# A longer lag between scores and turned exponentials, with mixing products, best-expert sweep and row norms in other quarters of a step

## The edit

The transposes of the exponentials come one quarter later (two tiles behind the scores in place of one), and so do the products with the values and the divisions behind them; the buffer of values has four turns in place of two. The fourth mixing product moves from VectorE's last quarter to ScalarE's second, and the seventh from ScalarE's third quarter to its fourth, behind the exponential. The sweep for the best expert (`chosen`) moves from the second quarter to the first, the row norms' sums (`row_stats`) from the second to the third, and two of the four normalizations (`norm`) from the fourth to the second. The rest follows from that: scratch places in the banks, two semaphores for the key biases apart from the values, and the order of two sets of transposes at the end of a step. The lines below are cut to the core.

```diff
-        vb = sb("vb", [P, 2, 2 * T, HP, 2 * VW])
+        vb = sb("vb", [P, 4, 2 * T, HP, 2 * VW])
...
-                    after(b_va, g + 1)
-                    after(b_vv, g + 1)
+                    after(b_cfa, g + 1)
+                    after(b_cfv, g + 1)
...
-                    s, tt = (S2, t - 1) if t else (S3, T - 1)
+                    s, tt = (S2, t - 2) if t > 1 else (S3, t + 2)
...
-                    if t in (2, 3) and runs(0):
-                        norm(u, par % 2, (2 * t - 4, 2 * t - 3))
+                    if t == 2 and runs(0):
+                        norm(u, par % 2, (2, 3))
                     if runs(S2):
...
-                    if t in (1, 2) and runs(S1):
-                        for h in ((5, 6), (7,))[t - 1]:
+                    if t > 0 and runs(S1):
+                        for h in ((4,), (5, 6), (7,))[t - 1]:
                             ins = nc.scalar.activation(kmix[:, k1, h, :], kt[:, k1, :], ACT.Copy, scale=mix_sb[:, h:h + 1])
-                        if t == 2:
+                        if t == 3:
                             ins.then_inc(b_kma, 1)
+                    if t == 1 and runs(0):
+                        norm(u, par % 2, (0, 1))
+                    if t == 3 and runs(0):
+                        norm_turned(u, par % 2)
                     if t == 3 and runs(S3):
...
                         nc.scalar.activation(ctxt[:, :], bank[2][:, :], ACT.Copy).then_inc(c_ct, 1)
-                    if t == 3 and runs(0):
-                        norm_turned(u, par % 2)
...
-                    s, tt = (S2, t - 1) if t else (S3, T - 1)
+                    s, tt = (S2, t - 2) if t > 1 else (S3, t + 2)
...
-                    s, tt = (S2, t - 2) if t > 1 else (S3, t + 2)
+                    s, tt = (S2, 0) if t == 3 else (S3, t + 1)
...
+                    if t == 3 and runs(0):
+                        need(pe, b_va, g1 + 1)
+                        turn_norm(g0, k0)
                     if t == 3 and runs(S3):
...
-                    if t == 3 and runs(0):
-                        need(pe, b_va, g1 + 1)
-                        turn_norm(g0, k0)
...
                         v_.tensor_reduce(mx[:, t % 2, :], sc, X, ALU.max).then_inc(b_mx, 1)
-                        if t == 3 and runs(S1):
-                            mix(4, last=True)
...
                         for h in (1, 2, 3):
-                            mix(h, last=False)
-                    s, tt = (S2, t - 2) if t > 1 else (S3, t + 2)
+                            mix(h, last=h == 3)
+                    s, tt = (S2, 0) if t == 3 else (S3, t + 1)
...
-                    if t == 1:
-                        chosen(1)
+                    if t == 0:
+                        chosen(1, 2)
...
                         v_.reciprocal(rden[:, tt % 2, :, :], cp[:, :, :, DH]).then_inc(b_rd, 1)
-                    if t == 1:
-                        chosen(2)
+                    if t == 0:
+                        chosen(3, 4, 5, 6, 7, 8)
+                    if t == 2:
+                        routed(2, 3)
                         row_stats(0)
-                        chosen(3)
+                        routed(4)
                         row_stats(2)
-                        chosen(4, 5, 6, 7, 8)
-                    if t == 2:
-                        routed(2, 3, 4)
```

More of the change, by code:

```diff
@@ L207, in build @@
         b_q = sem("b_q"); b_qt = sem("b_qt"); b_k = sem("b_k"); b_kt = sem("b_kt")
-        b_kmv = sem("b_kmv"); b_kma = sem("b_kma"); b_v = sem("b_v"); b_va = sem("b_va"); b_vv = sem("b_vv")
+        b_kmv = sem("b_kmv"); b_kma = sem("b_kma"); b_cfa = sem("b_cfa"); b_cfv = sem("b_cfv"); b_v = sem("b_v"); b_va = sem("b_va"); b_vv = sem("b_vv")
         b_sc = sem("b_sc"); b_mx = sem("b_mx"); b_sub = sem("b_sub"); b_exp = sem("b_exp"); b_ptr = sem("b_ptr")
@@ L655, in body2 @@
                         need(act, b_v, 2 * g1 + 2)
-                        need(act, b_pv, T * (g1 - 1))
+                        need(act, b_pv, T * (g1 - 3))
                         need(act, b_cbs, 4 * g1)
@@ L659, in body2 @@
                         src = bank[3][:, 0:2 * VX].rearrange("p (t w) -> p t w", t=2)
-                        nc.scalar.activation(cbf[:, 0:2, :], src[:, :, D:VX], ACT.Copy)
+                        nc.scalar.activation(cbf[:, 0:2, :], src[:, :, D:VX], ACT.Copy).then_inc(b_cfa, 1)
                         for q in range(2):
                             for odd in range(2):
-                                ins = nc.scalar.activation(v_to(k1, 0, q, odd), v_from(src, q, odd), ACT.Copy)
+                                ins = nc.scalar.activation(v_to((par - S1) % 4, 0, q, odd), v_from(src, q, odd), ACT.Copy)
                         ins.then_inc(b_va, 1)
@@ L878, in body2 @@
                             need(pe, b_cn, T * NG)
+                            need(pe, c_z, ARGMAX * (g5 + 1))
                             need(pe, c_rt, ROUTE * (g5 - 1) + 4)
@@ L889, in body2 @@
                     if runs(s):
-                        g, k = u - s, (par - s) % 2
+                        g, k = u - s, (par - s) % 4
                         need(pe, b_pt, n + 1)
@@ L897, in body2 @@
                             for q in range(2):
-                                ins = mm(bank[tt % 2][q * SEQ:(q + 1) * SEQ, hp * 2 * VW:(hp + 1) * 2 * VW],
+                                ins = mm(bank[t % 2][q * SEQ:(q + 1) * SEQ, hp * 2 * VW:(hp + 1) * 2 * VW],
                                          pt[:, tt % 2, hp, q * SEQ:(q + 1) * SEQ], vb[:, k, 2 * tt + q, hp, :],
@@ L1043, in _ @@
             at = [bank[0][:, c0 + i * T * E:c0 + (i + 1) * T * E].rearrange("p (t e) -> p t e", t=T) for i in range(2)]
[L1044 to L1047, removed]
+            c1 = c0 + 2 * T * E
+            c2 = c1 + T * (E + 1)
+            zc = bank[0][:, c1:c2].rearrange("p (t e) -> p t e", t=T)
+            zm = bank[0][:, c2:c2 + T * E].rearrange("p (t e) -> p t e", t=T)
+            r4 = [bank[i // 2][:, c2 + T * E + i % 2 * T:c2 + T * E + (i % 2 + 1) * T] for i in range(4)]
             def argmax(g, kr, n):
@@ L1265, in body2 @@
                                          ALU.subtract).then_inc(b_sub, 1)
-                    elif t == 3 and runs(S1):
-                        mix(4, last=True)
                     if t == 0 and runs(0):
@@ L1285, in body2 @@
                         need(dve, b_v, 2 * g1 + 1)
-                        need(dve, b_pv, T * (g1 - 1))
+                        need(dve, b_pv, T * (g1 - 3))
                         need(dve, b_cbs, 4 * g1)
@@ L1289, in body2 @@
                         src = bank[2][:, 0:2 * VX].rearrange("p (t w) -> p t w", t=2)
-                        v_.tensor_copy(cbf[:, 2:4, :], src[:, :, D:VX])
+                        v_.tensor_copy(cbf[:, 2:4, :], src[:, :, D:VX]).then_inc(b_cfv, 1)
                         for q in range(2):
                             for odd in range(2):
-                                ins = v_.tensor_copy(v_to(k1, 1, q, odd), v_from(src, q, odd))
+                                ins = v_.tensor_copy(v_to((par - S1) % 4, 1, q, odd), v_from(src, q, odd))
                         ins.then_inc(b_vv, 1)
@@ L1296, in body2 @@
                         for h in (1, 2, 3):
-                            mix(h, last=False)
-                    s, tt = (S2, t - 2) if t > 1 else (S3, t + 2)
-                    cp = bank[tt % 2][:, 0:PV_END].rearrange("p (a b c) -> p a b c", a=HP, b=2)
+                            mix(h, last=h == 3)
+                    s, tt = (S2, 0) if t == 3 else (S3, t + 1)
+                    cp = bank[t % 2][:, 0:PV_END].rearrange("p (a b c) -> p a b c", a=HP, b=2)
                     g, k = u - s, (par - s) % 2
```

## What the kernel has to compute

```python
h = gelu(layernorm(x).reshape(128, 64, 512) @ W + b)                    # x: 128 x 256 x 128
n = layernorm(h)
q, k = n @ Wq.T, n @ Wk.T
v = split_heads(n @ Wv.T)
scores = (einsum('bld,hd,bsd->bhls', q, mixing, k) + (n @ Wb.T) over s) / 4
h = h + merge_heads(softmax(scores) @ v) @ Wd.T + bd
n = layernorm(h)
probs = softmax(n @ w_gating)                                          # 6 experts, per token the best one
h = h + gate * expert_out(token, best)                                 # expert: gelu(layernorm(n) @ w1) @ w2
```

## Where the time went without the edit

| what | value |
|---|---|
| median of 3 runs | 565.12 us |
| the profiled execution | 564.0 us, span 562.2 us |
| TensorE matmul busy in the span | 488.4 us, 87% |
| VectorE / ScalarE / GpSimd busy | 400.5 / 356.3 / 364.7 us |
| one steady step of `body2`, 246.97 to 264.42 us | 17.45 us |
| TensorE / VectorE / ScalarE / GpSimd busy in that step | 15.56 / 14.80 / 11.66 / 13.22 us |
| TensorE's waits from 200 to 340 us (8 steps): exponentials, one-hot of the best expert, normalized rows, mixing products | 5.4 / 3.4 / 2.6 / 2.0 us |

### One profiled run, no edit

How to read it: one execution, slowest core, us unless ns; L and a number is a source line. 1 busy time by engine, 2 the same in 40 slices (tenths; PEclk the granted TensorE clock), 3 DMA queues, 4 the chain that set the end, 5 groups by cost and what they waited for, 6 DMA issues and landing times.

```text
span 562.2 us, 15528 instructions
## 1 busy us (share of the span) xinstructions
PE 488.4 (87%) x4183; PEld 373.1 (66%) x4184; DVE 400.5 (71%) x1400; ACT 356.3 (63%) x777; POOL 364.7 (65%) x606
## 2 busy tenths in 40 slices
PE   2779999987899999988997889987869999999992
PEld 1679899963445555545554455554559999999991
DVE  6867888724689888889887888889866555555550
ACT  1669999976777676677664767665456455454450
POOL 5747878824444477877776777777576765565662
PEclk9989999997999999999999999999999999999997
DMA  8547666800000000000000000000556322222220
GB/s 318 152 114 178 173 174 187 234 1 1 2 0 3 1 18 14 17 16 21 22 11 11 20 19 15 14 21 11 130 173 184 105 72 67 68 71 61 69 62 6
DMA packets 32636, 39.91 MB, mean 71 GB/s; under 512 B 5296, under 2 KB 19250, under 8 KB 32578
## 3 DMA queue, kind: packets, MB, share of 16 engines
q1 hardware_dynamic: 27648, 30.43, 19.7%
q0 software_dynamic: 4256, 8.53, 4.5%
q10 hardware_dynamic: 674, 0.27, 0.2%
HBM read 29.88 MB, written 9.66 MB: 70 GB/s over the span
## 4 chain that ended last, share of the span: by engine, by line
PE 56%; DVE 19%; issue 10%; ACT 6%; POOL 5%; DMA 1%; SPq 0%; DVEq 0%; POOLq 0%; ACTq 0%
PE bank L807 11%; PE bank L795 11%; PE bank L720 6%; PE bank L840 5%; DVE xs L1230 3%; PE bank L733 3%; POOL rs L416 3%; DVE mx L1259 3%; PE bank L857 3%; PE bank L911 3%; PE bank L898 3%; PE bank L868 3%; PE bank L912 2%; PE bank L822 2%; PE bank L783 2%
## 5 line engine op out<-in xcount | busy, mean ns | idle before, releaser
L436 POOL DMA_INDIRECT rows<-row,pos x64 | 67.6, 1056 | 28.9 <-issue 22.9
L534 POOL DMA_INDIRECT out<-eo_b,er_b x53 | 56.9, 1074 | 41.6 <-DVE eo_b L1201 25.0
L840 PE MATMUL bank<-xs,qt 128*64 128x512 f32 x256 | 70.5, 630 | 6.0 <-DVE xs L1230 5.6
L807 PE MATMUL bank<-w_sb,xs 128*128 x552 | 73.3, 276 | 2.7 <-DVE xn_area L1201 2.3
L720 PE MATMUL bank<-tok_area 128*128 128x128 f32 x512 | 70.5, 282 | 0.0
L1259 DVE TENSOR_REDUCE mx<-bank 128x8 f32<-128x512 f32 x64 | 43.9, 686 | 36.0 <-PE bank L843 32.9
L807 PEld LDWEIGHTS bank<-w_sb,xs 128*128 128x128 f32 x552 | 67.2, 192 | 3.4 <-issue 3.2
L720 PEld LDWEIGHTS bank<-tok_area 128*128 128x128 f32 x512 | 65.3, 196 | 1.5
L644 ACT ACTIVATE pe_<-pr 128x512 f32<-128x512 f32 x64 | 40.1, 627 | 41.0 <-DVE pr L1264 40.7
L636 ACT ACTIVATE pt<-bank 128x512 f32<-128x512 f32 x64 | 38.0, 594 | 43.6 <-PE bank L868 43.3
L1007 DVE BATCH_NORM_STATS2 st<-xs 128x6 f32<-128x128 f32 x256 | 55.0, 278 | 14.6 <-POOL nm L418 9.8
(11 more groups left out here) (192 smaller groups left out, 1047.9 us busy)
## 6 DMA issues: line engine op xcount, KB each, us to landing
xs<-in_x SPq DMA_DIRECT2D x64, 256.0 KB, 2.8
tok_out<-in_w SPq DMA_DIRECT2D x16, 256.0 KB, 2.8
er_b<-rows SPq DMA_DIRECT2D x53, 66.0 KB
w_sb<-in_w SPq DMA_DIRECT2D x12, 256.0 KB, 5.3
tok_area<-rows SPq DMA_DIRECT2D x16, 66.0 KB, 2.3
rows<-row,pos POOLq DMA_INDIRECT x64, 2.5
out<-eo_b,er_b POOLq DMA_INDIRECT x53, 2.4
rows<-pad SPq DMA_DIRECT2D x12, 66.0 KB
```

The source lines that it names most:

```text
L436: nc.gpsimd.indirect_dma_start(out=rows[:, :], out_offset=bass.IndirectOffsetOnAxis(ap=pos[:, k, t:t + 1], axis=0), in_=row[:, k, t, 0:ROW ...
L534: nc.gpsimd.indirect_dma_start(out=out, out_offset=bass.IndirectOffsetOnAxis(ap=r[:, TOKEN:TOKEN + 1].bitcast(I32), axis=0), in_=o, in_off ...
L807: ins = mm(dst[:, 0:D], hidt[:, on.k(3), c, :], w2_sb[:, bass.ds(e2, 1), c, :], start=(c == 0), stop=(c == HC - 1))
L840: mm(sc[s * SEQ:(s + 1) * SEQ, :], qt[:, k, c:c + SEQ], kmix[:, k, :, c:c + SEQ], start=True, stop=False, skip_group_check=True)
```

## A guess before measuring

VectorE, then the last mixing product opening the next scores, was taken to bound each 17.45 us step. Taking 2.8 us off and putting 2.6 on saves 3 to 4 us over some 16 steps; drain may cost 1: 561 us, range 551 to 569.

## Timing with the edit

Run time went up by 1.3%.

The changed kernel took 572.44 us (median of 4 runs), the kernel before 565.17 us: a ratio of 1.0126 with a 95% interval of 1.0102 to 1.0149, so slower by 1.3%. The profiled execution took 569.78 us, with a span of 567.9 us.

What follows compares the result with a forecast made beforehand.

Steps and rivals of the forecast that it cites:

- The sum for a looped step: Steady step where attention groups overlap, 17.45 us before: 2.8 us off the loop, 2.6 us on, net gain 0.2 us.
- the time by which VectorE came late to the third row maximum: VectorE reaches the third score tile's row maximum 1.76 us late; moving sweep and norms was counted to save 1.6 us.
- the tail of subtraction, exponential and product: End of a step, before the next scores: subtraction 0.69 us, exponential 0.63, last mixing product on ScalarE 0.71, joining the loop.
- TensorE's waits for exponentials go, but they don't lie on this loop: In a steady step, TensorE's waits for exponentials vanish, but the loop setting the step's time gains nothing from that.
- The number of steps: Overlapping attention groups, about 150 to 395 us: the 0.2 us gain holds over some 16 steps, 3 to 4 us.
- the first steps: Start of the overlapping stretch: without a backlog on VectorE, these steps gain nothing.
- The drain: End of the overlapping groups: transposed exponentials come a quarter later, which may cost 1 us.
- The rival that the prediction named: ScalarE's queue reaches the last exponential late, adding 0.3 us a step, for 570 us; slower overall was given 0.29.

## Looking back

### Why the prediction was wrong

The forecast was 561 us, faster by 0.7%; measured were 572.44 us, slower by 1.3%.

*Main cause.* The change puts TensorE's idle time of a step into one wait of 1.8 to 2.8 us for the last mixing product, and behind some of these waits the granted clock falls to half (0.50, against 1.00 in the same steps of the kernel before), so that four score matmuls of 1.08 us together take 1.97. One such fall cost 4.2 us. Eight throwaway matmuls in each such wait, which leave the wait's end where it was, held the clock at 1.00 from 136 to 388 us and took the changed kernel from 571.84 to 562.05 us on one chip, below the 565.49 us of the kernel before. That the falls, and not the longer chain, make the change slower is therefore shown.

*The sum for a looped step was right.* The prediction took 2.8 us off the loop (the time by which VectorE came late to the third row maximum, and the fourth mixing product) and put 2.6 us on it (row norms, subtraction, exponential, seventh product), for 0.2 us a step. In the looped steps the trace shows 17.15 us against 17.45, a gain of 0.3. VectorE begins the third row maximum 0.03 us after the scores end, and the tail of subtraction, exponential and product ends the loop, as counted. ScalarE runs this tail in its written order, product behind exponential: the Trainium skill, "TensorE: Matmul & The Clock Gate", section "Architectural detail: the array is 16× 32×32, not 1× 128×128", calls its queue a strict first-in, first-out one, and the trace agrees (copy at 251.35 us, exponential at 251.83, product at 252.35).

*The step that failed: "TensorE's waits for exponentials go, but they don't lie on this loop".* The prediction treated idle time of TensorE off the loop as free, and so took every matmul at its full-clock duration; its sum has no term for the clock. The amount of waiting hardly changed (from 200 to 340 us, eight steps: before, 5.4, 3.4, 2.6 and 2.0 us in waits of at most 0.8, together 1.7 us a step, and one more of 2.0 us for a key copy; after, 16.1 us, 2.0 a step). What changed is that it lay together, one wait in each step. That is not a full rule for the falls: the kernel before kept its clock at 1.00 behind that one wait of 2.0 us, and with the two products alone moved the clock fell four times from 200 to 340 us with no wait over 1.0 us.

*The number of steps was mis-sized too.* The 17.45 us step is that of the looped steps and those after them. The unrolled steps 4 to 8 took 16.7 us on average before (66.88 us for four) and 17.0 after (68.16), a loss of 0.3 each at full clock: before, TensorE had no wait for a mixing product from 160 to 246 us, so VectorE's last product did not set the pace there and there was little to take off, while after it waits 1.75 to 1.97 us a step for the seventh. The prediction let all 16 steps gain. Of the first steps it said that they gain nothing; from step 2 to step 4 they lost 6.2 us. At step 4 the changed kernel was 5.3 us behind the kernel before, with the throwaway matmuls 1.2. The drain, for which the prediction allowed 1 us, cost nothing: both kernels take 188.4 us behind step 16. By its own terms (3 to 4 us off, 1 us on) the forecast would have been 562 to 563 us, not 561.

*The rival that the prediction named did not come.* ScalarE, with the fourth product and two more norms in its second quarter, was to reach the last exponential late and lengthen the loop by 0.3 us. In a looped step it reached it 0.1 us after the subtraction ended (251.83 against 251.73), and the loop got shorter. The time that the rival gave, 570 us, was near the measured one for another reason.

*The parts of the change.* With the seventh product back ahead of the last exponential the changed kernel took 553.35 us, 2% less than before: the placement of that one instruction turned a gain into a loss. With the products alone moved, the kernel before took 594.68 us. With the lag alone put back, the changed kernel took 565.84 us: small waits for exponentials came back, the large one was broken up (at most 1.2 us in one piece), and the falls between 320 and 346 us did not come. Why among equal waits of 2.07 us some lose the clock and others do not was not settled.

### What to carry to other kernels

Before calling a wait of TensorE harmless, ask what the change does to where its waits lie: a rearrangement that gathers several short waits into one can cost more in granted clock than it saves in the loop (here 9.8 us, which throwaway matmuls in the waits gave back). Where an instruction's result opens the next step, put it ahead of the work that the next step needs later; here one product moved ahead of one copy and one exponential is worth some 18 us. And count a step's gain separately for the first, the unrolled and the looped steps, as each may have another limit.

### What the runs showed of the hardware

In the changed kernel TensorE's clock fell in or soon after waits of 2.0 to 2.8 us, though not each time: behind seven waits of 1.9 to 2.1 us between 200 and 310 us the clock stayed at 1.00, and with those that ended at 322.67 us (2.07 long) and 341.38 us (2.00 long) it fell to 0.50. In the kernel before it stayed at 1.00 behind a wait of 1.98 us that ended at 307.00 us. With the two products alone moved, it fell to 0.50 behind waits of 1.00 and 0.64 us with 0.63 us of transposes between them. The lower level then lasted for several microseconds of dense work (0.50 in the windows from 148 to 156 us). A float32 matmul of 128 columns showed up as two records, and took 0.235 us when fourteen ran one behind the other (3.29 us).
